# A decoder layer on eight cores: a new order of work ahead of the scores, with spectra by kind and fp32 keys and values

**Trace summary.** The page is one execution under the profiler, slowest core; times in us unless marked ns, Lnnn a source line. Parts: engine busy times, 40 slices in busy tenths (PEclk is TensorE's granted clock), DMA queues, the critical chain, the costliest instruction groups (busy, mean ns, idle before and its releaser), DMA issues.

```text
span 99.5 us, 1647 instructions; the slowest of 8 cores (96.5 to 99.5 us)
## 1 busy us (share of the span) xinstructions
PE 80.7 (81%) x563; PEld 55.5 (56%) x563; DVE 71.5 (72%) x144; ACT 52.0 (52%) x110; POOL 42.1 (42%) x39
## 2 busy tenths in 40 slices
PE   5858398998969199569786989999987999959930
PEld 5756274564615043257254869899975564938720
DVE  0000089999998962999999999317996979798821
ACT  1400797704978126677995479954379421016600
POOL 1000000000099684002572995999119898607020
PEclk9999999999999966999999999999999999999995
DMA  0899999999999999610000000000000000000000
GB/s 15 224 231 306 330 328 280 320 293 369 344 297 313 339 329 341 249 74 0 0 0 7 0 0 0 0 0 7 0 0 0 0 0 7 0 0 0 0 0 26
DMA packets 4038, 12.50 MB, mean 126 GB/s; under 512 B 704, under 2 KB 1344, under 8 KB 3776
## 3 DMA queue, kind: packets, MB, share of 16 engines
q1 hardware_dynamic: 3600, 12.09, 38.0%
q10 hardware_dynamic: 432, 0.33, 1.4%
HBM read 12.35 MB, written 0.07 MB: 125 GB/s over the span
## 4 chain that ended last, share of the span: by engine, by line
DVE 39%; POOL 18%; PE 17%; DMA 9%; issue 8%; ACT 4%; ACTq 1%; POOLq 1%; DVEq 0%
DMA wk_col<-in_wk_col 9%; POOL ffn L336 6%; POOL mx_s L343 6%; DVE mx_q L662 5%; DVE ffn L655 3%; PE ps L808 3%; PE ps L908 3%; PE ps L731 2%; POOL probs L319 2%; DVE x L497 2%; DVE mx_blocks L645 2%; DVE k_sin L630 2%; POOL small L312 2%; PE ps L878 2%; DVE probs L559 2%
## 5 line engine op out<-in xcount | busy, mean ns | idle before, releaser
L336 POOL TENSOR_TENSOR ffn<-ffn,mx_blocks 128x1024 f32<-128x1024 f32 x6 | 12.0, 2006 | 26.3 <-DVE mx_blocks L650 26.3
L343 POOL TENSOR_TENSOR mx_s<-mx_q,mx_blocks 128x1024 bf16<-128x1024 bf16 x6 | 14.2, 2366 | 8.8 <-DVE mx_q L666 8.8
L878 PE MATMUL ps<-values,probs 128*128 128x129 f32 x96 | 14.5, 282 | 0.9 <-POOL probs L319 0.5
L444 ACT ACTIVATE probs<-ps,small 128x256 f32<-128x256 f32 x24 | 12.4, 569 | 4.9 <-PE ps L857 3.1
L878 PEld LDWEIGHTS ps<-values,probs 128*128 128x128 f32 x96 | 12.9, 191 | 3.5 <-issue 1.2
L857 PE MATMUL ps<-q_t,k_ctx_t 128*128 128x256 f32 x32 | 9.2, 389 | 1.1 <-DVE small L637 1.1
L541 DVE SCALAR_TENSOR_TENSOR q_t<-ctx_t,q_t 128x1024 f16<-128x1024 f32 x1 | 1.2, 1226 | 11.9 <-ACT q_t L370 11.9
L731 PE MATMUL ps<-warm 128*128 128x128 bf16 x118 | 8.7, 245 | 1.0 <-DVE warm L480 1.0
L731 PEld LDWEIGHTS ps<-warm 128*128 128x128 bf16 x118 | 8.1, 112 | 1.8 <-DVE warm L480 1.0
L472 ACT ACTIVATE mx_c<-ffn 128x1024 bf16<-128x1024 f32 x6 | 6.3, 1056 | 2.3 <-POOL ffn L336 1.2
L670 DVE STREAM_TRANSPOSE w_t<-mx_s 128x1024 bf16<-128x1024 bf16 x4 | 5.0, 1243 | 3.2 <-POOL mx_s L343 3.1
(11 more groups left out here) (159 smaller groups left out, 165.4 us busy)
## 6 DMA issues: line engine op xcount, KB each, us to landing
ffn<-in_ffn SPq DMA_DIRECT2D x6, 512.0 KB, 15.3
wq<-in_wq SPq DMA_DIRECT2D x1, 2048.0 KB, 20.7
wo<-in_wo SPq DMA_DIRECT2D x1, 2048.0 KB, 26.7
ctx_t<-in_ctx_t SPq DMA_DIRECT2D x1, 512.0 KB, 8.5
wk_ctx<-in_wk_ctx SPq DMA_DIRECT2D x1, 512.0 KB, 10.3
wv_ctx<-in_wv_ctx SPq DMA_DIRECT2D x1, 512.0 KB, 11.2
wk<-in_wk SPq DMA_DIRECT2D x1, 512.0 KB, 23.6
wv<-in_wv SPq DMA_DIRECT2D x1, 512.0 KB, 23.1
```

The source lines that it names most:

```text
L336: pool.tensor_tensor(by_block(ffn[:, i]), by_block(ffn[:, i]), per_block(mx_blocks[:, 1, i]), ALU.mult)\
L343: pool.tensor_tensor(by_block(mx_s[:, i % 2]), by_block(mx_q[:, i % 2]), per_block(mx_blocks[:, 2, i]), ALU.mult)\
L444: act.activation(probs[:, i], ps[:, SBANKS[i % 4], 0:GW], ACT.Exp, bias=shift if kt < CT else seq_bias[:, kt - CT:kt - CT + 1], scale=k_rm ...
L878: last = pe.matmul(ps[:, o_bank(g, r), r * VW:(r + 1) * VW], probs[:, i, r * P:(r + 1) * P], values[:, kt, g], start=(i % KT == 0 and r == ...
```

**Timings so far.**

| what | before |
|---|---|
| time, median of 3 runs (lowest to highest) | 105.38 us (101.63 to 106.49) |
| the profiled execution: its time; span of the slowest core | 101.63 us; 99.5 us |
| spans of the 8 cores | 96.5 to 99.5 us |
| busy: TensorE, VectorE | 80.7 us (81%), 71.5 us (72%) |
| busy: ScalarE, GpSimd | 52.0 us (52%), 42.1 us (42%) |
| first exponentials; statistics of the second layer norm | 57.84 us; 84.79 us after the start |
| matmuls of the queries' projection | at granted clock 0.66 from 35 to 40 us |

**Task.**

```python
def _L0_attn_ref(x, W_q, W_kv, W_o):          # 16 heads of 16; B=2, S=256, D=256
    q, kv = (x @ W_q.T), (x @ W_kv.T)         # as heads
    qf, kvf = fft(q), fft(kv)                 # each over the head, then divided by its l2 norm
    kvf = jnp.cumsum(kvf, axis=1)             # along the sequence
    return ifft(qf * kvf).real.reshape(B, S, D) @ W_o.T

def _L0_xattn_ref(x, h_ctx_kv, ...):          # 16 query heads, 4 key heads, HEAD_DIM 128, context T=512
    q, k = rms_norm(x @ wq), rms_norm(x @ wk); v = x @ wv
    k_ctx, v_ctx = rms_norm(h_ctx_kv @ wk_ctx), h_ctx_kv @ wv_ctx
    q, k = rope(q), rope(k)
    k_full, v_full = [k_ctx, k], [v_ctx, v]   # 512 + 256 keys, repeated for 4 query heads each
    scores = einsum('blhd,bmhd->bhlm', q, k_full) * scale + mask   # causal among the 256
    return softmax(scores) @ v_full @ wo

def _L0_ffn_ref(x, w_gate, w_up, w_down):     # 256 -> 1024 -> 256, numbers rounded in blocks of 32
    inter = silu(q_act(x) @ q_w(w_gate).T) * (q_act(x) @ q_w(w_up).T)
    return q_act(inter) @ q_w(w_down).T

x = _layernorm(x + attn(x)); x = _layernorm(x + xattn(x, ctx)); x = _layernorm(x + ffn(x))
```

**Patch.** The two spectra are made and normalised by kind (those of kv first, then those of q), read from PSUM, with the square taken on ScalarE. x is added by TensorE into the PSUM bank of the attention's output, and the statistics are read there. Both layer-norm roots and the root of the sequence's keys are square roots on ScalarE with a reciprocal on VectorE; two table loads of ScalarE are added, in the tail. The low half of the context is made on GpSimd. Keys and values of the sequence are products in fp32 of `x1_t` and the loaded weights, with no halves. The causal mask becomes a bf16 product of the identity and a table `hidden`, added to the scores. The orders of all engines and of the loads are new.

```diff
 PE_ORDER = [
-    ("warm", 0), ("features", 0), ("features", 1), ("project", 0), ("project", 1), ("combine_out", 0), ("k_ctx", 0),
-    ("k_ctx", 1), ("k_ctx", 2), ("cumsum", 0), ("k_ctx", 3), ("v_ctx", 0), ("spec_turn", 0), ("spec_turn", 1),
-    ("v_ctx", 1), ("attn_out", 0), ("v_ctx", 2), ("k_sums", 0), ("attn_out", 1), ("v_ctx", 3), ("x1_turn", 0),
...
+    ("warm", 0), ("features", 0), ("features", 1), ("project", 0), ("project", 1), ("project", 2), ("project", 3),
+    ("combine_out", 0), ("k_ctx", 0), ("k_ctx", 1), ("cumsum", 0), ("residual_in", 0), ("residual_in", 1), ("k_ctx", 2),
+    ("spec_turn", 0), ("spec_turn", 1), ("k_ctx", 3), ("attn_out", 0), ("attn_out", 1), ("v_ctx", 0), ("v_ctx", 1),
+    ("x1_turn", 0), ("x1_turn", 1), ("v_ctx", 2), ("k_sums", 0), ("k_seq", 0), ("k_seq", 1), ("v_ctx", 3), ("q_project", 0), ("k_select", 0),
+    ("q_project", 1), ("k_sums", 1), ("v_seq", 0), ("k_select", 1), ("q_turn", 0), ("v_seq", 1), ("scores", 0), ("scores", 1), ("scores", 2),
...
 ACT_ORDER = [
-    ("features", 0), ("features", 1), ("high", 0), ("high", 1), ("spec", 0), ("spec", 1), ("root", 0), ("root", 1),
-    ("m_out", 0), ("k_ctx", 0), ("high", 2), ("v_ctx", 0), ("spec_turn", 0), ("spec_turn", 1), ("k_ctx", 1), ("v_ctx", 1),
-    ("k_ctx", 2), ("k_ctx", 3), ("mx_abs", 0), ("k_sums", 0), ("mx_abs", 1), ("x1_turn", 0), ("v_ctx", 2), ("q_sq", 0),
-    ("q_root", 0), ("high", 3), ("x1_turn", 1), ("high", 4), ("q_sq", 1), ("k_root", 0), ("q_root", 1), ("k_seq", 0),
-    ("v_ctx", 3), ("exp_table", 0), ("k_seq", 1), ("v_seq", 0), ("q_turn", 0), ("v_seq", 1), ("k_sums", 1), ("exp", 0),
...
+    ("features", 0), ("features", 1), ("high", 0), ("high", 1), ("square", 0), ("square", 1), ("root", 0), ("root", 1), ("square", 2), ("square", 3),
+    ("high", 2), ("m_out", 0), ("k_ctx", 0), ("root", 2), ("root", 3), ("k_ctx", 1), ("k_ctx", 2), ("spec_turn", 0), ("spec_turn", 1), ("k_ctx", 3), ("v_ctx", 0),
+    ("ln_root", 0), ("ln_root", 1), ("v_ctx", 1), ("x1_turn", 0), ("x1_turn", 1), ("v_ctx", 2), ("mx_abs", 0), ("k_sums", 0), ("k_seq", 0), ("k_seq", 1), ("v_ctx", 3),
+    ("k_root", 0), ("q_sq", 0), ("q_root", 0), ("k_sums", 1), ("mx_abs", 1), ("q_sq", 1), ("q_root", 1), ("k_root", 1), ("exp_table", 0), ("v_seq", 0), ("q_turn", 0), ("v_seq", 1),
...
+    ("exp", 22), ("mx_abs", 5), ("exp", 23), ("o_turn", 2), ("root_table", 1), ("o_turn", 3),
+    ("o_turn", 4), ("ln_root", 2), ("silu_table", 0), ("xq", 1), ("silu", 0), ("root_table", 2), ("down_turn", 0), ("down_turn", 1), ("iq", 0), ("iq", 1), ("iq", 2), ("iq", 3), ("ln_root", 3),
 DVE_ORDER = [
-    ("low", 0), ("low", 1), ("norm_sum", 0), ("norm_sum", 1), ("unit", 0), ("unit", 1), ("tables", 0), ("low", 2),
-    ("product", 0), ("product", 1), ("mx_scale", 0), ("norm", 0), ("mx_scale", 1), ("scale", 0), ("norm", 1),
-    ("x1_low", 0), ("mx_add", 0), ("q_rope", 0), ("scale", 1), ("q_scale", 0), ("x1_low", 1), ("low", 3), ("mx_round", 0),
-    ("low", 4), ("mx_clip", 0), ("mx_add", 1), ("k_inv", 0), ("key_bias", 0), ("k_turn", 0), ("mx_round", 1), ("q_rope", 1), ("k_turn", 1),
-    ("mx_clip", 1), ("k_sel", 1), ("q_scale", 1), ("mx_scale", 2), ("mx_add", 2), ("drain", 0), ("mx_turn", 0),
-    ("drain", 1), ("mx_turn", 1), ("mx_add", 3), ("mx_round", 2), ("mx_round", 3), ("mx_clip", 2), ("mx_add", 4),
-    ("drain", 2), ("drain", 3), ("mx_turn", 2), ("mx_clip", 3), ("mx_round", 4), ("halves", 0), ("drain", 4),
-    ("mx_clip", 4), ("mx_add", 5), ("mx_turn", 3), ("mid_norm", 0), ("centre", 0), ("quant_x", 0), ("mx_round", 5),
-    ("mx_clip", 5), ("gate", 0), ("fin", 0),
+    ("low", 1), ("norm_sum", 0), ("norm_sum", 1), ("unit", 0), ("unit", 1), ("norm_sum", 2), ("norm_sum", 3), ("unit", 2), ("unit", 3), ("low", 2),
+    ("product", 0), ("product", 1), ("tables", 0), ("mx_scale", 0), ("stats", 0), ("stats", 1), ("scale", 0), ("scale", 1),
+    ("key_bias", 0), ("mx_scale", 1), ("mx_add", 0), ("mx_round", 0), ("mx_clip", 0), ("k_turn", 0), ("k_inv", 0), ("q_rope", 0), ("q_scale", 0),
+    ("q_rope", 1), ("q_scale", 1), ("k_inv", 1), ("k_turn", 1), ("mx_add", 1), ("mx_round", 1),
+    ("mx_clip", 1), ("mx_scale", 2), ("mx_turn", 0), ("mx_add", 2), ("mx_round", 2), ("drain", 0), ("mx_clip", 2),
+    ("mx_turn", 1), ("mx_add", 3), ("mx_round", 3), ("mx_clip", 3), ("drain", 1), ("mx_turn", 2), ("mx_add", 4), ("mx_round", 4), ("mx_clip", 4),
+    ("drain", 2), ("mx_turn", 3), ("mx_add", 5), ("mx_round", 5), ("mx_clip", 5), ("drain", 3), ("halves", 0), ("drain", 4),
+    ("mid_norm", 0), ("centre", 0), ("quant_x", 0), ("gate", 0), ("fin", 0),
 ]
 POOL_ORDER = [
-    ("mx_unit", 0), ("mx_unit", 1), ("norm", 0), ("mx_unit", 2), ("norm", 1), ("mx_unit", 3), ("k_seq", 0), ("k_add", 0),
-    ("k_inv", 0), ("k_seq", 1), ("mask", 4), ("k_add", 1), ("mask", 10), ("mx_unit", 4),
-    ("mx_back", 0), ("mask", 16), ("mx_back", 1), ("mask", 18), ("mx_back", 2),
-    ("mx_unit", 5), ("mx_back", 3), ("mx_back", 4), ("norm", 2), ("mx_back", 5), ("norm", 3),
+    ("ctx_low", 0), ("hidden", 0), ("mx_unit", 0), ("mx_unit", 1), ("mx_unit", 2), ("k_seq", 0), ("k_add", 0), ("k_seq", 1), ("k_add", 1), ("mx_back", 0),
+    ("mx_unit", 3), ("mx_back", 1), ("mx_unit", 4), ("mx_back", 2), ("mx_unit", 5), ("mx_back", 3), ("mx_back", 4), ("mx_back", 5),
 ]
 LOADS = [
-    "ctx_t", "wk_ctx", "w_ot", "idft", "ident", "rope_q", "cum", "wv_ctx", "ffn3", "x_tok", "ffn0", "ffn1", "ffn2", "wq",
-    "ffn5", "fold", "wk", "rope_k", "wv", "ffn4", "wo", "mask",
+    "ctx_t", "wk_ctx", "w_ot", "idft", "ident", "cum", "wv_ctx", "mask", "ffn0", "rope_q", "wq", "wk", "ffn1", "rope_k", "wv", "ffn2", "ffn3",
+    "ffn4", "ffn5", "fold", "wo",
 ]
...
-                    pool.wait_ge(S["ln_var"], i + 1)
-                    pool.tensor_tensor(var, var, minus_half[:, 0:1], ALU.pow).then_inc(S["ln_inv"], 1)
...
-                    pool.wait_ge(S["k_var"], 1)
-                    pool.tensor_tensor(sums, sums, minus_half, ALU.pow).then_inc(S["k_inv_seq"], 1)
...
+                if what == "ctx_low":
+                    pool.wait_ge(S["split_high"], 1)
+                    high_part, low_part = (ctx_pair[:, part].rearrange("p k n -> p (k n)") for part in (0, 1))
+                    pool.tensor_tensor(low_part, ctx_in[:], high_part, ALU.subtract).then_inc(S["ctx_low"], 1)
+                elif what == "hidden":
                     pool.wait_ge(S["d_mask"], 16)
-                    pool.wait_ge(S["exp_done"], i + 1)
-                    p = probs[0:QB, i].rearrange("p (h n) -> p h n", h=REP)
-                    pool.tensor_tensor(p, p, mask[0:QB, 0].unsqueeze(1).broadcast_to([QB, REP, QB]), ALU.mult).then_inc(S["masked"], 1)
+                    pool.tensor_scalar(hidden[:].rearrange("p (h n) -> p h n", h=REP),
+                                       mask[:, 0].unsqueeze(1).broadcast_to([P, REP, QB]), -1.0, UNSEEN, ALU.add, ALU.mult)\
+                        .then_inc(S["hidden_done"], 1)
...
+                elif what == "square":
+                    m, t = divmod(i, TT)
                     act.wait_ge(S["projected"], i + 1)
-                    act.activation(squares[:, i], ps[:, 2 + i], ACT.Square)
-                    act.copy(spec[:, i], ps[:, 2 + i]).then_inc(S["spec_out"], 1)
+                    act.activation(squares[:, i], ps[:, spec_bank[m][t], 0:D], ACT.Square).then_inc(S["squared"], 1)
...
+                elif what == "ln_root":
+                    act.wait_ge(S["ln_stats"], i + 1)
+                    act.wait_ge(S["pool_consts"], 3)
+                    var = mean_var[:, i % 2, 1:2]
+                    act.activation(var, var, ACT.Sqrt, bias=ln_eps).then_inc(S["ln_root"], 1)
...
-                    act.wait_ge(S["k_selected"], 1)
-                    act.activation(k_rms[:, 0:CT * NKV].rearrange("p (m g) -> p m g", g=NKV), selected(0, CT), ACT.Sqrt, bias=k_eps).then_inc(S["k_root"], 1)
+                    act.wait_ge(S["k_selected"], i + 1)
+                    m0, m = (CT, TT) if i else (0, CT)
+                    act.activation(k_rms[:, m0 * NKV:(m0 + m) * NKV].rearrange("p (m g) -> p m g", g=NKV), selected(i, m), ACT.Sqrt, bias=k_eps)\
+                        .then_inc(S["k_root"], 1)
...
-                    act.wait_ge(S["k_inv" if kt < CT else "k_inv_seq"], 1)
-                    if kt >= CT:
+                    act.wait_ge(S["k_inv"], 1 if kt < CT else 2)
+                    if kt == KT - 1:
                         act.wait_ge(S["bias_ready"], 1)
...
                 elif what == "unit":
+                    m, t = divmod(i, TT)
                     dve.wait_ge(S["norm_root"], i + 1)
                     step(dve.reciprocal(norms[:, i], norms[:, i]), "norm_inv")
+                    for c in range(2):
+                        dst, src = (v.rearrange("p (a h s) -> p a h s", a=2, h=8) for v in
+                                    (spec[:, m, t, c * P:(c + 1) * P], ps[:, spec_bank[m][t], c * P:(c + 1) * P]))
```

(81 more changed lines are left out.)

210 lines of the change are left out of this document (83 added, 127 removed).

**Outcome.** Change in run time: +9.3%.

The changed kernel is slower: 115.41 us in the median of 13 runs against 104.58 us, and 1.093 times the kernel before (95% interval 1.086 to 1.101). The profiled execution took 111.45 us, with a span of 109.5 us on its slowest core, against 101.63 and 99.5.

The account below looks back on a forecast made before the run. It took a serial chain over a nearly full VectorE to bound the kernel before the scores, then TensorE with VectorE behind it. Span 99.5 minus about 6.5 gives 93, with launch 95, somewhat more for the median: 96.5 us, range 92.5 to 101.

Parts of the forecast that it names:

- its sum for the score stage: Score stage: VectorE's rounding, transposes, scaling and drains take about 25 us and waits, against TensorE's 26 to 27; end near 77.
- GpSimd's scalings and the slow VectorE scaling leave the first layer norm: Ahead of the scores: ScalarE roots remove about 3.8 us lost to two GpSimd ffn scalings, then a 2.0 us VectorE scaling.
- VectorE places its tables and one weight scaling, some 4 us, ahead of the statistics: Before the first layer norm: VectorE still has some 4 us of tables and one scaling to do, limiting the gain.
- The cumulative sum comes 1.5 us earlier: Early stage: x from TensorE, one context split on GpSimd and kv spectra first bring the sum about 1.5 us earlier.
- The first exponential 8 to 11 us earlier, near 48 us: Start of the score stage: all gains ahead of it together bring the first exponential some 8 to 11 us earlier.
- fp32 keys and values cost 1.5 us more: Keys and values of the sequence: fp32 products cost roughly 1.5 us more of TensorE.
- A chunk's rounding costs VectorE 2.9 us, so 25 us against TensorE's 26 to 27: Score stage: five of six chunks remain at about 2.9 us each, two passes of 1.13 us and a clip.
- The last clip stands ahead of a drain: End of the score stage: VectorE's last clip precedes the last group's drain, so VectorE too ends the stage, near 77 us.
- The tail keeps its length: After the second layer norm: 13 us stay; a ScalarE root replaces a GpSimd power of like length, table loads hide.
- The way to a slower kernel that was named: Whole kernel: in-order VectorE's waits hold the products, a low clock eats the rest, 104 us; slower by over 2%: 0.04.
- a low granted clock over the fp32 products: Denser fp32 products on TensorE: a granted clock such as 0.66 eats the rest of the gain, ending at 104 us.

Follow-up runs that it names:

- two versions with other orders of VectorE's list: Changed kernel with the statistics and two drains moved earlier (mean span 104.8 us), and the same with the first rounding behind the ropes (105.5 us).

**Why the prediction of a faster kernel was wrong.**

The forecast was 96.5 us, within 92.5 to 101, and the kernel became slower by 9.3%. The main cause: VectorE, not TensorE, sets the pace of the changed kernel from the first layer norm to the first drain of the score stage, and its passes still hold later drains. It is busy 75.0 us against 71.5 before, waits for GpSimd included, gets less of it done early (15.9 against 19.7 us between 12.9 and 33.8 us, in the mean of the eight cores), and the rest falls into the score stage, where its passes wait for GpSimd's and stand ahead of the drains that TensorE needs. TensorE waits 4.9 to 5.0 us for the first drain on every core. The step of the prediction that failed most is its sum for the score stage, in which VectorE's rounding takes 2.9 us a chunk and keeps up with TensorE: it took 4.3 us a chunk and did not. Four measurements carry this. With two drains moved earlier in VectorE's list and nothing else, the cores' mean span fell from 107.7 to 104.8 us. With the second ffn chunk loaded ahead of wq as well, it fell to 102.1, so 5.6 of the 9.2 us between 107.7 and the 98.5 of the kernel before were won back by the order of lists alone. With GpSimd's last weight scaling cut to a quarter and VectorE's work untouched, it fell from 107.7 to 104.1. And with half of the new fp32 products and all mask products taken from TensorE it was 107.2, only 0.5 us less.

Point by point:

- *GpSimd's scalings and the slow VectorE scaling leave the first layer norm* was right: from the first statistics to the first turn of the result the kernel needs 1.9 us instead of 6.5, and the scaling 0.54 instead of 2.0. The 2.0 us were a wait for a GpSimd pass, which the prediction did not see: it took the length for a property of the operation.
- *VectorE places its tables and one weight scaling, some 4 us, ahead of the statistics* is a step that failed. The scaling's second chunk is loaded behind wq and wk now and landed at 31.8 us, so VectorE stood idle 3.2 us and the statistics came at 33.76, 6.2 us later than before (4.6 in the mean of the cores). Durations were taken from rows, the arrival of the data was not checked. Taken alone, though, this step cost little: with the statistics moved ahead of that scaling the mean span stayed at 107.7 us.
- *The cumulative sum comes 1.5 us earlier* failed: it came 0.2 us later in the mean. With one of the two context splits on GpSimd, VectorE's own split took 2.31 us instead of 1.22, about what both took before. On three of the eight cores the context keys behind them also ran at a granted clock of 0.62, at the lower level of 1.2 GHz in part of the stretch, after TensorE had stood idle 1.9 us on the core profiled: 4.40 us for twelve matmuls that take 2.75 at 1.00, and the sum came 1.8 us later on that core.
- *The first exponential 8 to 11 us earlier, near 48 us* failed, and its base was misread. It came at 56.62 us, and before it was 51.50, not 57.84; in the means of the cores it came 3.0 us later. The GpSimd power of 2.08 us held only the exponentials of the sequence's keys, never the first ones. The rope of the queries, which the sum did not follow, moved from 39.27 to 49.36 us (8.2 us in the mean). On most cores it stands behind weight scalings and a rounding in VectorE's list; on three, the profiled one among them, it also waits for the queries' products, which TensorE makes behind the sequence's keys now.
- *fp32 keys and values cost 1.5 us more* was near: 3.81 and 3.86 us instead of 2.79 and 2.75, 2.1 us more. The keys' share is on the profiled core's chain, but the end hardly moves with it: with half of these products and the mask products left out, the mean span fell by 0.5 us.
- *A chunk's rounding costs VectorE 2.9 us, so 25 us against TensorE's 26 to 27* is the step that broke the score stage, by its size: the three passes took 4.3 us per chunk in the mean (1914, 1520 and 849 ns), and the stage from the first exponential to the second norm 38.9 us, against 33.3 before with about the same TensorE work (31.2 and 30.7 us). So the second norm came at 95.47 us, where the forecast had about 78. Durations from stretches in which GpSimd was idle were used for one in which it works. When GpSimd's scalings back were cut to a quarter of their columns, with VectorE's work untouched, the mean span fell by 3.6 us, and by 2.1 us on top of two versions with other orders of VectorE's list. The Trainium skill, page "SBUF — State Buffer", section "Who interferes with whom", states it as a lock on a pair of ports that the two engines share: whichever of the two starts first holds it for its whole instruction and the other waits, a VectorE instruction with two inputs in SBUF contends with a GpSimd instruction that reads SBUF, and VectorE's reductions are exempt. By that rule the trace agrees: a pass of 1.22 us took 2.17 and ended 1.1 us after GpSimd's, while reductions kept their 1.2 us.
- *The last clip stands ahead of a drain* saw the right kind of trouble at the wrong place: the first drain was held, and TensorE idled 4.9 us there.
- *The tail keeps its length* was right: 14.0 against 14.7 us from the second norm's statistics on.
- The way to a slower kernel that was named (VectorE in order, waits for weights and beside GpSimd, drains that hold the products) is what happened, at a chance of 0.04 and a price of 104 us. Its other half, a low granted clock over the fp32 products, was not it: on the core profiled they took 3.81 us, against 3.72 on a core whose clock was 1.00. The clock fell behind the wait for the first drain instead, to 0.50 for 2.3 us or more; what that costs by itself no run separates.

What stays open: 3.6 us between the best order tried (102.1) and the kernel before (98.5). GpSimd's share of it, 2.1 to 3.6 us when its scalings back are cut, was measured on other orders and not on that one; neither was the share of TensorE's added products. An order that scales the first chunks while VectorE waits for the attention products, as the kernel before does, was not tried with the new arithmetic. The early drains were not tried in the kernel before either, so part of what they win may not be part of what the change lost.

**What to carry to other kernels.**

When the engine lists are rewritten, sum what each in-order engine must have done by each handover, with the arrival of its data, and not only the durations on the chain; idle time that the second busiest engine spends early comes back later, ahead of something that others wait for. A pass that moves between VectorE and GpSimd, or that newly runs beside the other, is priced with the other's pass added, from a stretch where both work. Before moving a start forward, ask which engine paces what follows: here a first exponential 4.8 us earlier was worth nothing. And an operation that takes far longer than its neighbours of the same shape is a sign to look at what ran beside it.

**What the runs showed of the hardware.**

- Two splits, one on GpSimd (2.13 us) and one on VectorE (2.31 us), laid side by side, were done 3.2 us after the first began; both on VectorE, one behind the other (1.23 and 1.22 us), took 2.4 us. The Trainium skill, page "Perfetto Trace Analysis", section "Optimizing Scalar/DVE Operations", warns that shifting work between these two might not help; the trace agrees.
- Even an operation on one column per partition waits its turn: 1.43 us for a 128x1 VectorE addition (L581) while GpSimd scaled, 1.92 in the version with the statistics moved, where its neighbour of the same shape took 0.15.
- The order of the loads decides when data come, long after they are issued: the 512 KB chunk issued at 9.32 us, right behind wq and wk (2.5 MB), landed 22.5 us later, at 31.8, behind wq at 28.3 and wk at 29.5. Loaded ahead of those two, it no longer held VectorE.
- After TensorE had stood idle 4.9 us its granted clock was 0.50 in the next 2.3 us, and 1.00 again from 76.5 us on, after it had worked without a break.
